# Two graph layers on one core: TensorE's step put in another order, small operations moved between engines

### What is the reference?

```
def edgeconv(x, src, dst, wa, ba, g, be, rm, rv, wb, bb):
    x_i, x_j = x[dst], x[src]
    m = relu(concat([x_i, x_j - x_i]) @ wa.T + ba)
    m = (m - rm) * (g * rsqrt(rv + 1e-5)) + be
    return segment_sum(m @ wb.T + bb, dst, N)

h = relu(edgeconv(x, src, dst, layer 1 weights))
h = h / max(norm(h, axis=-1), 1e-12)
out = layernorm(x + edgeconv(h, src, dst, layer 2 weights))   # eps 1e-5
```

### Which lines change?

- TensorE's step: the first products of step i+1 come first, then the edge rows of step i+2 are turned, then the messages' products; then the node sums of both halves, the edge sums of both halves, and last the node rows of step i+3 are turned. Before, the rows were turned one step ahead at the step's start, and each half's sums stood apart. The new order has four more waits on semaphores a step.
- ScalarE makes the middle part of the messages (`round_rests`), which VectorE did; eps goes into ScalarE's square root as its bias, in the place of an addition on VectorE. ScalarE's order changes.
- VectorE copies the edges' places (`place`) once for four steps in the second layer, and not at all in the first. Residuals and square sums of both halves stand together.
- SyncE stores one or two steps behind in place of four, loads the residual by halves, and the loads for the check of all edges come in seven pieces over several steps, where they came as four together.

```
                 def step(i, slot):                                  # TensorE
-                    turn_edges(i + 1, 1 - slot)
...
-                    if exists(i, 1):
-                        turn_nodes(i + 1, 1 - slot)
-                        node_sums(i, slot, 0)
-                    edge_sums(i, slot, 0)
                     edge_first_products(i + 1, 1 - slot)
                     node_first_products(i + 1, 1 - slot)
...
+                    if exists(i, 1) and to_come(i + 2):
+                        turn_edges(i + 2, slot)
+                    message_products(i + 1, 1 - slot)
...
+                    if exists(i, 1):
+                        node_sums(i, slot, 0)
+                        node_sums(i, slot, 1)
+                    edge_sums(i, slot, 0)
+                    edge_sums(i, slot, 1)
+                    if not exists(i, 1):
+                        turn_edges(2, 0)
...
+                    if to_come(i + 3):
+                        turn_nodes(i + 3, 1 - slot)
...
-                    message_products(i + 1, 1 - slot)
-                    if exists(i, 1):
-                        node_sums(i, slot, 1)
-                    edge_sums(i, slot, 1)
...
+                def round_rests(i, slot):                           # ScalarE
+
+                    act.wait_ge(L["mrest_made"], i + 1)
+                    nc.scalar.activation(msg_part[:, slot, 1, :], msg_rest[:, slot, :],
+                                         ACT.Copy).then_inc(L["mmid_made"], 1)
...
+                        nc.scalar.activation(root[:, slot, :], meanvar[:, slot, :, 1], ACT.Sqrt,
+                                             bias=eps_col[:, 0:1]).then_inc(L["root_made"], 1)
...
                 def step(i, slot):
-                    copy_edges(i + 1, 1 - slot)
-                    if exists(i, 1):
-                        round_nodes(i + 1, 1 - slot)
...
+                    if exists(i, 1) and to_come(i + 2):
+                        round_nodes(i + 2, slot)
                     relu_messages(i + 1, 1 - slot)
...
+                    elif n == 1 and exists(i, 2):
+                        normalise(i - 2, slot, (0,))
+                    relu_nodes(i + 1, 1 - slot)
+                    round_messages(i + 1, 1 - slot)
                     if n == 1 and exists(i, 1):
                         root_of(i - 1, 1 - slot)
...
+                    if to_come(i + 2):
+                        copy_edges(i + 2, slot)
+                    round_rests(i + 1, 1 - slot)
                     if n == 0:
+                        relu_out(i, slot, 0)
                         relu_out(i, slot, 1)
-                    elif exists(i, 1):
-                        normalise(i - 1, 1 - slot, 0)
+                    elif exists(i, 2):
+                        normalise(i - 2, slot, (1, 2, 3, 4, 5))
...
                     mark(0)                                         # VectorE
-                    dve.wait_ge(L["mrest_made"], i + 1)
-                    V.tensor_copy(msg_part[:, slot, 1, :], msg_rest[:, slot, :]).then_inc(L["mmid_made"], 1)
                     mark(1)
...
-                    dve.wait_ge(L["var_made"], i + 1)
-                    V.tensor_scalar(sumsq_min[:, slot, :], meanvar[:, slot, :, 1], LN_EPS, None,
-                                    ALU.add).then_inc(L["sums_min"], 1)
```

More of the change, by code:

```diff
@@ L219, in gnn_kernel @@
         w_turned = sem("w_turned")
+        eps_made = sem("eps_made")
         w_copied = sem("w_copied")
@@ L253, in layer @@
             L.sems["x_loaded"] = [sem(f"x_loaded_{n}_{s}") for s in range(2)]
-            L.sems["res_loaded"] = [sem(f"res_loaded_{n}_{s}") for s in range(2)]
+            L.sems["res_loaded"] = [sem(f"res_loaded_{n}_{s}_{h}") for s in range(2 * n) for h in range(HALVES)]
             L.sems["rows_gathered"] = [sem(f"rows_gathered_{n}_{s}") for s in range(2)]
@@ L304, in over_steps, with to_come, all_steps @@
                     step(i + j, j % 2)
+        def to_come(i):
+            return not isinstance(i, int) or i <= LAST
+        def all_steps(eng, step, first=0, unrolled=2):
+            over_steps(eng, step, first, LAST - 4, unrolled)
+            for i in range(LAST - 4, LAST):
+                step(i, i % 2)
         def over_nodes(eng):
@@ L335, in _, with load_all @@
                 sp.dma_start(v_rows[k:k + 1, :, :], v_part[0:1, k, :, :]).then_inc(v_moved, 16)
-            def load_all():
+            def load_all(part):
                 sp.wait_ge(next_cleared, 2)
[L338 to L342, removed]
+                k, q = part // 2, P8 // 2
+                rows = slice(q, P8) if part % 2 else slice(0, q)
+                if k < 2:
+                    t, to = ((src, all_src_i), (dst, all_dst_i))[k]
+                    sp.dma_start(to[rows, :], t.rearrange("(p w) -> p w", w=W8)[rows, :]).then_inc(all_loaded, 16)
+                    return
+                if part % 2:
+                    rows = slice(q, P8 - 1)
+                    sp.dma_start(all_next_i[P8 - 1:P8, 0:W8 - 1],
+                                 dst[E - W8 + 1:E].rearrange("(p w) -> p w", p=1)).then_inc(all_loaded, 16)
+                sp.dma_start(all_next_i[rows, :],
+                             dst[1:E - W8 + 1].rearrange("(p w) -> p w", w=W8)[rows, :]).then_inc(all_loaded, 16)
             for L in layers:
@@ L368, in step @@
                 def step(i, slot):
-                    if exists(i, 2):
-                        load(L, i, slot)
                     if L.n == 1 and exists(i, 1):
[L372 to L379, removed]
-                if L.n == 0:
-                    load_all()
-                with sp.Fori(4, LAST - 1, 2) as i:
+                        for s in range(HALVES):
+                            load_residual(i + 1, 1 - slot, s)
+                    if exists(i, lag):
+                        store(i - lag, (slot + lag) % 2)
+                    if to_come(i + 5):
+                        load(L, i + 5, 1 - slot)
+                if L.n == 1:
+                    for i in range(2):
+                        for s in range(HALVES):
+                            load_residual(i, i, s)
+                for i in range(2, 5):
+                    load(L, i, i % 2)
+                first = 4
+                for i in range(4):
+                    step(i, i % 2)
+                if L.n == 0:
+                    first = 28
+                    for i in range(4, first):
+                        step(i, i % 2)
+                        if i >= 14 and i % 2 == 0 and i < 26:
+                            load_all((i - 14) // 2)
+                with sp.Fori(first, LAST - 6, 2) as i:
                     step(i, 0)
                     step(i + 1, 1)
[L385 to L388, removed]
+                for i in range(LAST - 6, LAST):
+                    step(i, i % 2)
                 if L.n == 0:
@@ L394, in _ @@
                     load(layers[1], 1, 1)
-                for i in (LAST - 2, LAST - 1):
+                for i in range(LAST - lag, LAST):
                     store(i, i % 2)
@@ L577, in edge_first_products @@
                     pe.wait_ge(L["gt_made"], i + 1)
+                    if exists(i, 1):
+                        pe.wait_ge(L["mrest_made"], i)
                     pre = ps_e[:, 0:HALVES * SLOTS]
@@ L583, in node_first_products @@
                 def node_first_products(i, slot):
+                    if exists(i, 1):
+                        pe.wait_ge(L["act_made"], i)
                     for s in range(HALVES):
@@ L643, in step @@
-                    edge_sums(i, slot, 0)
                     edge_first_products(i + 1, 1 - slot)
                     node_first_products(i + 1, 1 - slot)
-                    if n == 0 and isinstance(i, int) and i % SET_STEPS == SET_STEPS - 4:
+                    if exists(i, 1) and to_come(i + 2):
+                        turn_edges(i + 2, slot)
+                    message_products(i + 1, 1 - slot)
+                    if n == 0 and isinstance(i, int):
+                        set_work(i)
@@ new lines, in step, with set_work @@
+                    if exists(i, 1):
+                        node_sums(i, slot, 0)
[4 more added lines that the diff above has]
+                        turn_edges(2, 0)
+                    if n == 0 and isinstance(i, int):
+                        set_done(i)
+                    if to_come(i + 3):
+                        turn_nodes(i + 3, 1 - slot)
+                def set_work(i):
+                    if i % SET_STEPS == SET_STEPS - 4 or i == 4 or i == LAST - 4:
+                        pe.wait_ge(L["xl_made"], HALVES * min(i + 3, STEPS))
+                    if i % SET_STEPS == SET_STEPS - 4:
@@ L647, in step @@
                         turn_found(i // SET_STEPS + 1)
-                    if n == 0 and isinstance(i, int) and i == 4:
+                    elif i == 4:
                         for s in range(2, SETS):
                             count_rows(s)
```

(140 more changed lines are left out.)

35 lines of the change are left out of this document (12 added, 23 removed).

### What did one profiled run look like?

The page is one execution under the profiler, slowest core; times in us unless marked ns, Lnnn a source line. Parts: engine busy times, 40 slices in busy tenths (PEclk is TensorE's granted clock), DMA queues, the critical chain, the costliest instruction groups (busy, mean ns, idle before and its releaser), DMA issues.

```text
span 1647.8 us, 47081 instructions
## 1 busy us (share of the span) xinstructions
PE 1589.6 (96%) x14502; PEld 1507.1 (91%) x14502; DVE 1490.2 (90%) x6581; ACT 1227.4 (74%) x2885; POOL 1023.9 (62%) x1074
## 2 busy tenths in 40 slices
PE   2899999999999999999979999999999999999997
PEld 2799999999999999999969999999999999999997
DVE  7698989999899998999859999999999999999998
ACT  1566666666666666666648888888888888888887
POOL 2677666766666666666636666666666666666662
PEclk9899999999999999999999999999999999999999
DMA  2565555555555555555537777777777777777775
GB/s 54 179 192 173 177 178 171 178 174 176 170 178 179 177 168 177 172 174 178 177 124 226 240 240 241 243 239 242 242 240 244 238 241 239 244 240 239 242 243 183
DMA packets 215938, 330.92 MB, mean 201 GB/s; under 512 B 30062, under 2 KB 198256, under 8 KB 215879
## 3 DMA queue, kind: packets, MB, share of 16 engines
q1 hardware_dynamic: 181703, 259.50, 47.8%
q0 software_dynamic: 34176, 70.80, 16.6%
HBM read 227.17 MB, written 103.02 MB: 200 GB/s over the span
## 4 chain that ended last, share of the span: by engine, by line
PE 92%; POOL 2%; DVE 2%; DMA 2%; issue 1%; ACT 0%; DVEq 0%; ACTq 0%; POOLq 0%
PE ps_z L616 20%; PE ps_u L590 16%; PE ps_z L626 15%; PE ps_x L571 10%; PE ps_e L579 8%; PE ps_g L563 7%; PE ps_e L601 7%; PE ps_e L580 7%; PE ps_e L598 2%; POOL gathered L468 2%; DMA gathered<-in_x_dram,edge_idx 1%; DVE packed L934 0%; DMA gathered<-h_dram,edge_idx 0%; DVE found L929 0%; DMA win_src_i<-in_src_dram,win_idx 0%
## 5 line engine op out<-in xcount | busy, mean ns | idle before, releaser
L468 POOL DMA_INDIRECT gathered<-in_x_dram,edge_idx x524 | 514.8, 982 | 287.2 <-issue 134.7
L468 POOL DMA_INDIRECT gathered<-h_dram,edge_idx x524 | 495.5, 946 | 304.1 <-PE ps_g L563 159.8
L616 PE MATMUL ps_z<-wp,act_t 128*128 128x128 f32 x3144 | 436.9, 275 | 0.9 <-DVE wp L1060 0.3
L616 PEld LDWEIGHTS ps_z<-wp,act_t 128*128 128x128 f32 x3144 | 392.6, 192 | 1.9 <-ACT act_t L760 1.1
L590 PE MATMUL ps_u<-x_part,wl_part 128*128 128x384 f32 x1572 | 369.1, 370 | 2.7 <-ACT x_part L742 1.8
L626 PE MATMUL ps_z<-msg_part,onehot 128*128 128x128 bf16 x4716 | 349.3, 219 | 2.2 <-DVE msg_part L1106 2.2
L791 ACT ACTIVATE y_out<-y_sum,shift,rinv 128x128 f32<-128x128 f32 x780 | 341.4, 494 | 0.5 <-DVE shift L1182 0.5
L626 PEld LDWEIGHTS ps_z<-msg_part,onehot 128*128 128x128 bf16 x4716 | 308.1, 98 | 9.3 <-DVE onehot L1094 2.5
L590 PEld LDWEIGHTS ps_u<-x_part,wl_part 128*128 128x128 f32 x1572 | 283.4, 190 | 17.2 <-ACT x_part L742 2.1
L1086 DVE TENSOR_TENSOR x_part<-ps_x,x_part 128x384 fp32r<-128x384 f32 x524 | 264.5, 546 | 2.9 <-ACT x_part L742 2.9
L760 ACT ACTIVATE act_t<-ps_u,cols 128x768 f32<-128x768 f32 x262 | 235.2, 898 | 15.8 <-PE ps_u L590 15.8
(11 more groups left out here) (130 smaller groups left out, 2078.7 us busy)
## 6 DMA issues: line engine op xcount, KB each, us to landing
x_in<-in_x_dram SPq DMA_DIRECT2D x131, 384.0 KB
x_in<-h_dram SPq DMA_DIRECT2D x131, 384.0 KB
res_in<-in_x_dram SPq DMA_DIRECT2D x131, 384.0 KB
h_dram<-y_out SPq DMA_DIRECT2D x130, 384.0 KB
out_dram<-y_out SPq DMA_DIRECT2D x130, 384.0 KB, 2.8
gathered<-in_x_dram,edge_idx POOLq DMA_INDIRECT x524
gathered<-h_dram,edge_idx POOLq DMA_INDIRECT x524
all_src_i<-in_src_dram SPq DMA_DIRECT2D x1, 488.3 KB
```

What stands on the lines that cost most here:

```text
L468: nc.gpsimd.indirect_dma_start(out=gathered[:, slot, k, :], out_offset=None, in_=table, in_offset=bass.IndirectOffsetOnAxis(ap=edge_idx[:, ...
L616: nc.tensor.matmul(ps_z[0:PN, s, t * C:(t + 1) * C], act_t[:, slot, at:at + PN], wp[:, n, :], start=(t == 0), stop=False)
```

### How long did it take before?

| what | us |
|---|---|
| time, median of 3 runs (lowest, highest) | 1650.92 (1649.43, 1651.5) |
| the profiled execution's own time, and its span | 1649.71, 1647.8 |
| TensorE matmuls busy | 1589.6 (96%) |
| TensorE weight loads busy | 1507.1 (91%) |
| VectorE busy | 1490.2 (90%) |
| ScalarE busy | 1227.4 (74%) |
| GpSimd busy | 1023.9 (62%) |

### Faster or slower?

New time over old: 0.9895, so faster.

The changed kernel takes 1633.27 us (median of five runs, 1632.21 to 1636.39) against 1650.92 us before: a ratio of 0.9895, with a 95% interval of 0.9885 to 0.9906, so 17.6 us faster. The profiled execution took 1636.39 us, the slowest of the five, with a span of 1634.6 us. Busy shares of that span: TensorE's matmuls 96% as before, its weight loads 93% (91% before), VectorE 87% (90%), ScalarE 81% (74%).

What follows compares the result with a forecast made beforehand. The prediction took TensorE to bound both layers. From 1650.9 us it took 9 for the order and 1 for the check loads, added 1 or 2 for the layers' ends, and reached about 1642 us, range 1606 to 1658.

Steps and rivals of the forecast that it cites:

- TensorE bounds both layers; what VectorE is relieved of lies off the path: Both layers: TensorE's records fill 380 of 380 and 350 of 350 us; no matmul goes, so VectorE's relief wins nothing.
- The order wins 0.035 us a step, 9 us: Each step: turned edge rows fill 0.16 us idle before the messages' products, fewer kind changes; 0.035 us a step, 9 us.
- The check loads in pieces may save the 0.9 us of waits for gathered rows: First layer: loading the check in pieces may remove TensorE's only listed wait, 0.9 us for gathered rows; counted as 1 us.
- About 1 us more at each layer's end; the gap between the layers stays: Layer ends: sums of the last step but one read later, about 1 us each; over 10 us idle between layers stays.
- ScalarE comes late in the second layer, 1665 us: Second layer, strongest way to slower: ScalarE's messages' relu late, TensorE waits 0.15 us in 131 steps, about 1665 us.

### Why the time was inside the forecast, and which steps missed

The forecast was 1642 us, range 1606 to 1658, with faster as the likeliest; measured were 1633.27 us against 1650.92. The bound, the direction and the terms at the layers' ends were right. That the time fell inside the range is in part luck: the saving came from another place than the one named and the gain was nearly twice as big, and the range, 52 us wide, covered it.

**Main cause.** TensorE sets the step, and its step got shorter by 0.056 us (second layer, mean of 128 steps), or some 15 us in 262 steps, because f32 products no longer follow the bf16 edge sums; a transposition does. A product in that place costs about 0.055 us more: the first edge product took 0.49 us from its start to the next product's start before and 0.43 after. With the changed kernel's sums of the two halves set apart again, so that one half's node sums follow edge sums, the time rose to 1644.2 us, and with the node rows turned before the edge sums, so that the edge product follows them again, to 1647.1. With one half's edge sums moved behind the first node products in the old kernel, so that the edge product follows f32 sums, the first layer's step fell from 5.99 to 5.93 us with nothing taken from VectorE.

**"TensorE bounds both layers; what VectorE is relieved of lies off the path."** Right. Moving the messages' middle part to ScalarE in the old kernel gave 1649.1 us, 0.9993 of before with an interval of 0.9983 to 1.0003; putting it back on VectorE in the new kernel gave 1633.5 us, no change. The copies of places, eps, and the new order of stores and residual loads were not tried by themselves.

**"The order wins 0.035 us a step, 9 us."** The direction was right and the size too small: 0.056 us a step. The step that failed is the place where the saving was looked for. The forecast took it as a part of the 0.16 us that the weight load ahead of the messages' products stood idle, and of fewer changes between kinds of product; no row gave the share that it counted. The idle record vanished, and next to nothing came of it: the first node products take 1.24 to 1.25 us to the next start in both kernels, and the product with the bias rows behind them 0.11 us in place of 0.12. When the edge sums were put behind the first node products, the same 0.16 us stood ahead of the edge sums. So it goes with the products before it. Nor is it the count of changes, since turning the node rows before the sums keeps the count and loses 14 us. It is the kind of work that stands behind the bf16 run. The records show how a product pays: its weight load begins 0.05 us ahead of it behind the short bf16 matmuls and 0.11 us behind f32 ones, and from the load's start to the next product's start it is 0.54 us either way. In the old kernel with one half's edge sums moved, a load that began 0.02 us ahead, behind f32 sums, gave 0.52 us. Why a transposition hardly pays is only argued: in the page before, the loads for transpositions of node rows take 141 ns against 192 ns for the node sums' products, so they may catch up.

**"The check loads in pieces may save the 0.9 us of waits for gathered rows."** Wrong in that place: TensorE's waits for gathered rows between 100 and 800 us rose from 0.9 to 4.8 us, 4.1 of them between 100 and 250 us. That the pieces caused them is not shown: 1.8 us came at 118 to 120 us, before the first piece (142 us), near the old wait of 0.9 us at 125; and with the same pieces but the halves' sums apart TensorE had no wait from 130 to 250 us. The forecast did not see where the old burst stood: at 41 us, ahead of the running stream. With it gone, and with the new order's start, the third step's messages come 2.8 us earlier; how much each gives, and how much the granted clock (0.50 from 50 to 55 us before, 0.90 after), was not separated. With all pieces in one burst at step 4 of the changed kernel the waits between 100 and 250 us were gone, and TensorE stood still for 17.2 us once: 1651.9 us.

**"About 1 us more at each layer's end; the gap between the layers stays."** Right in size: +0.5 us from the first layer's last steps to the second layer's third, +1.3 us at the end, where TensorE waits 0.9 us for the residual of the last step but one.

**"ScalarE comes late in the second layer, 1665 us."** It did not: ScalarE rose to 333 of 350 us busy in the second layer, and TensorE lost 0.06 us in that stretch. The sum was also off: 0.15 us in 131 steps is 20 us, which on 1642 makes 1662. Being late was a real danger for another engine: in the old kernel with the edge sums of one half moved behind the first node products, VectorE was late with the low parts of the node rows, the second layer's step rose to 6.32 us in the mean, and the kernel took 1692.3 us.

### What carries over to other kernels?

When an engine is shown 100% busy, compare the starts of its groups, each from its start to the next, in both orders: a group that is longer in one order shows what its neighbour costs it, and an idle record need not. In a stream like this one, try work that minds least (here transpositions) behind a run of short bf16 matmuls, and f32 products behind f32 products. Before moving a block, ask when each consumer then gets its input: one order that gained 0.05 us a step in the first layer cost 0.34 us in the second.

### What did the runs show of the hardware that was not expected?

- The same f32 products pay by their predecessor: node sums 0.67 us behind f32 products and 0.72 behind bf16 sums; the first edge product 0.43 and 0.49; transposed node rows 0.66 and 0.67. For the edge product the time from its weight load's start to the next product's start was 0.54 us each time.
- A burst of seven loads, 1,465 KB, in SyncE's queue cost 17.2 us of TensorE's time in one wait in the running stream. The issue of its last large load took 7.84 us where a load takes 0.4, and a load of node rows issued at 97.6 us held TensorE until 115.6 us. In the kernel before the same bytes went out at the stream's start, where the third step's messages came 2.8 us later than in the changed kernel, for all causes together. Why the burst held the queue for so long was not settled; it was not the rate of all DMA engines together, which from 106 to 115.5 us, while TensorE waited, were busy for 0.25 of the time against 0.57 from 400 to 780 us in the changed kernel.
- After those 17 us the granted clock had fallen to its lower level, 1.2 GHz: 0.52 on average from 100 to 120 us, and the first transpositions then took 1.33 us to the next start in place of 0.66.
